# Graph attention, layer 0: the common maximum is subtracted ahead of the exponentials, and the vector engine's order changes

## What was changed

The score minus the item's own maximum, later multiplied by an exponential factor per item, becomes the score minus the common running maximum `last_max`, so the multiplication after the exponentials, its factor and half of the shrink argument are gone. The subtraction now stands behind the two scans of `maxima`. `maxima` of the next batch moves ahead of the weighing of item 3, `carry_on` behind that of item 1. Item 3 now shares the product buffer of item 2, and so waits for item 2's sum in place of item 1's; item 1 waits for item 1 of the batch before in place of item 3.

```diff
-                shrink_arg = sb(f"shrink_arg_{tag}", [P, 2, L, B + 1], fp32, ph)
-                shrink = [sb(f"shrink_{tag}{b}", [P, 2, L, B + 1], fp32, ph) for b in range(2)]
+                shrink_arg = sb(f"shrink_arg_{tag}", [P, L, B + 1], fp32, ph)
+                shrink = [sb(f"shrink_{tag}{b}", [P, L, B + 1], fp32, ph) for b in range(2)]
...
-                PROD = (0, 1, 2, 1)
+                PROD, FREED = (0, 1, 2, 2), (1, 2, 4, 7)
...
                         V.tensor_scalar(im, im, LOW, None, ALU.max)
                         dve.drain()
-                        V.tensor_tensor(sc[b][:, :, :, :], sc[b][:, :, :, :], bc(im, 2, S),
-                                        ALU.subtract).then_inc(scored, 1)
...
                         V.tensor_tensor_scan(flat(last_max)[:, ::-1], lifts[:, 1:][:, ::-1],
                                              flat(run_max[:, :, :])[:, ::-1], 0.0, ALU.add, ALU.max)
+                        dve.drain()
+                        V.tensor_tensor(sc[b][:, :, :, :], sc[b][:, :, :, :],
+                                        bc(last_max[:, :, 1:B + 1].rearrange("p l u -> p u l"), 2, S),
+                                        ALU.subtract).then_inc(scored, 1)
                         dve.wait_ge(shr_ok, k + 1)
-                        V.tensor_tensor(shrink_arg[:, 0, :, 1], run_max[:, :, 0], lift[:, :, 1], ALU.add)
-                        V.tensor_copy(shrink_arg[:, 0, :, 2:B + 1], lift[:, :, 2:B + 1])
+                        V.tensor_tensor(shrink_arg[:, :, 1], run_max[:, :, 0], lift[:, :, 1], ALU.add)
+                        V.tensor_copy(shrink_arg[:, :, 2:B + 1], lift[:, :, 2:B + 1])
                         dve.drain()
-                        V.tensor_tensor(shrink_arg[:, 1, :, 1:B + 1], item_max[:, :, 1:B + 1], last_max[:, :, 1:B + 1],
-                                        ALU.subtract)
-                        V.tensor_tensor(shrink_arg[:, 0, :, 1], shrink_arg[:, 0, :, 1], last_max[:, :, 1],
+                        V.tensor_tensor(shrink_arg[:, :, 1], shrink_arg[:, :, 1], last_max[:, :, 1],
                                         ALU.subtract).then_inc(shr_arg, 1)
 
                     def weigh(k, b, u):
 
-                        dve.wait_ge(summed, k * B + u + 1 + (2 if u % 2 else 0))
+                        dve.wait_ge(summed, k * B + FREED[u])
...
                         dve.wait_ge(kept, k * B + B)
-                        V.tensor_tensor(sc[b][:, :, :, :], sc[b][:, :, :, :],
-                                        bc(shrink[b][:, 1, :, 1:B + 1].rearrange("p l u -> p u l"), 2, S), ALU.mult)
                         V.tensor_copy(item_z[:, :, 0:1], run_z[1 - b][:, :, B:B + 1])
-                        dve.drain()
...
                             weights(k, b)
                             weigh(k, b, 0)
+                            weigh(k, b, 1)
                             carry_on(k, b)
-                            weigh(k, b, 1)
                             weigh(k, b, 2)
                             if ahead:
                                 scores(i + b, 1 - b)
+                                maxima(k + 1, 1 - b)
                             weigh(k, b, 3)
-                            if ahead:
-                                maxima(k + 1, 1 - b)
```

More of the change, by code:

```diff
@@ L1003, in shrinks @@
                         act.wait_ge(shr_arg, k + 1)
-                        A.activation(shrink[b][:, :, :, :], shrink_arg[:, :, :, :], ACT.Exp).then_inc(shr_ok, 1)
+                        A.activation(shrink[b][:, :, :], shrink_arg[:, :, :], ACT.Exp).then_inc(shr_ok, 1)
                     def lay_slots(b, i):
@@ L1038, in pass_on @@
                         A.activation(carry[u % 2][:, :], sums[b][u - 1][:, 0:T * D], ACT.Copy,
-                                     scale=shrink[b][:, 0, 0, u + 1:u + 2]).then_inc(passed_on, 1)
+                                     scale=shrink[b][:, 0, u + 1:u + 2]).then_inc(passed_on, 1)
                     with act.Fori(0, n) as i:
@@ L1174, in carry_on @@
                                         sums[1 - b][B - 1][:, 0:T * D].rearrange("p (l c) -> p l c", c=C),
-                                        bc(shrink[b][:, 0, :, 1], 2, C), ALU.mult).then_inc(carried, 1)
+                                        bc(shrink[b][:, :, 1], 2, C), ALU.mult).then_inc(carried, 1)
                     def weights(k, b):
@@ L1189, in weights @@
                         V.tensor_tensor_scan(run_z[b][:, :, :].rearrange("p l u -> p (l u)"),
-                                             shrink[b][:, 0, :, :].rearrange("p l u -> p (l u)"),
+                                             shrink[b][:, :, :].rearrange("p l u -> p (l u)"),
                                              item_z[:, :, :].rearrange("p l u -> p (l u)"), 0.0, ALU.mult, ALU.add
@@ L1199, in _ @@
                     V.memset(lifts[:, :], -BIG)
-                    V.memset(shrink_arg[:, :, :, :], LOW)
+                    V.memset(shrink_arg[:, :, :], LOW)
                     V.memset(tile[1][:, :], NT)
```

## The computation

```python
def _L0_gnn_ref(x, edge_index, edge_types, W, att_vectors, confounder_probs, edge_importance, bias):
    ...
    xt = jnp.einsum('ni,tio->tno', x, W)
    xj = xt[et, src].reshape(-1, H, C)
    xi = xt[et, dst].reshape(-1, H, C)
    x_cat = jnp.concatenate([xi, xj], axis=-1)
    scores = jnp.einsum('ehd,khd->ehk', x_cat, att_vectors)
    scores = jax.nn.leaky_relu(scores, negative_slope=0.2)
    pk = jax.nn.softmax(confounder_probs)
    alpha = jnp.einsum('ehk,k->eh', scores, pk)
    seg = et * N + dst
    m = jax.ops.segment_max(alpha, seg, num_segments=n_seg)
    a = jnp.exp(alpha - m[seg])
    denom = jax.ops.segment_sum(a, seg, num_segments=n_seg)
    alpha_n = a / denom[seg]
    msg = (xj * alpha_n[..., None]).reshape(-1, H * C)
    msg = msg * edge_importance[et][:, None]
    out = jax.ops.segment_sum(msg, dst, num_segments=N)
    return out + x @ W[0] + bias
```

## The kernel as it stood

| | |
|---|---|
| time before, median of 3 runs | 10037.34 us (10007.45 to 10052.33) |
| the profiled execution | 10051.11 us, span 10049.4 us |
| layer 0's loop of batches (56 batches) | about 453 to 2020 us of the span |
| in that stretch, 1567 us: PE / DVE / ACT / POOL busy | 1115.84 / 1150.77 / 368.88 / 950.31 us |
| mean granted TensorE clock in it | 0.85 |

### One profiled run, no edit

How to read it: one execution, slowest core, us unless ns; L and a number is a source line. 1 busy time by engine, 2 the same in 40 slices (tenths; PEclk the granted TensorE clock), 3 DMA queues, 4 the chain that set the end, 5 groups by cost and what they waited for, 6 DMA issues and landing times. The chain is left out here.

```text
span 10049.4 us, 82503 instructions
## 1 busy us (share of the span) xinstructions
PE 4598.4 (46%) x14536; PEld 2828.6 (28%) x14536; DVE 5052.1 (50%) x11741; ACT 1624.2 (16%) x3231; POOL 5845.7 (58%) x5427
## 2 busy tenths in 40 slices
PE   6277677732332322222222225566666666444442
PEld 5122232222222222221222212233333333333332
DVE  6377787755555544444444444444444443333333
ACT  1322222221111211111211112111111112000002
POOL 2465665526665466665466552555555634888885
PEclk8688888855555655555655555777777786555555
DMA  2422222432222222222222221444444431333335
GB/s 68 125 55 56 54 61 53 53 105 86 82 86 84 71 82 87 87 87 84 77 86 87 84 86 59 122 126 123 125 127 121 130 82 23 36 36 36 36 36 100
DMA packets 658399, 804.99 MB, mean 80 GB/s; under 512 B 289378, under 2 KB 496661, under 8 KB 657174
## 3 DMA queue, kind: packets, MB, share of 16 engines
q0 software_dynamic: 317424, 531.92, 24.8%
q1 hardware_dynamic: 340902, 272.29, 8.8%
HBM read 575.15 MB, written 228.61 MB: 80 GB/s over the span
## 5 line engine op out<-in xcount | busy, mean ns | idle before, releaser
L1788 POOL DMA_INDIRECT big<-table_layer,slot_records_L x2400 | 2328.5, 970 | 1637.3 <-DMA slot_records_L<-slot_records 885.6
L1807 PE MATMUL own_ps_L<-of_tile_L,big 50*128 50x16 f32 x1224 | 284.2, 370 | 2825.8 <-DVE fade_L L1892 2733.8
L2429 POOL DMA_INDIRECT sums_by_source<-msg,to x800 | 1254.6, 1568 | 260.7 <-issue 238.2
L983 POOL DMA_INDIRECT big<-table_layer,idx_L x912 | 970.3, 1064 | 638.4 <-DVE h L1160 321.4
L2066 PE MATMUL ps<-big,w 128*128 128x512 f32 x1792 | 946.9, 678 | 334.7 <-ACT big L2085 267.4
L1807 PEld LDWEIGHTS own_ps_L<-of_tile_L,big 50*128 50x128 f32 x1224 | 272.1, 325 | 2901.4 <-issue 2887.0
L2035 POOL DMA_INDIRECT big<-table_layer,rec_m x904 | 880.8, 974 | 275.4 <-issue 271.7
L2122 DVE SCALAR_TENSOR_TENSOR big<-ps,nbb,big 128x128 f32 x1792 | 546.0, 346 | 952.8 <-remote 678.2
L1074 PE MATMUL sums_L<-h,ident 128*128 128x512 f32 x1344 | 704.3, 673 | 333.2 <-DVE h L1160 184.7
L1914 DVE TENSOR_TENSOR_SCAN big<-h,products_L 128x1122 f32<-128x1122 f32 x300 | 747.6, 2492 | 25.1 <-issue 0.5
L2371 PE MATMUL psM<-h,same 128*128 x1600 | 412.7, 439 | 646.4 <-issue 646.4
(11 more groups left out here) (443 smaller groups left out, 7488.0 us busy)
## 6 DMA issues: line engine op xcount, KB each, us to landing
hidden_edge_parts<-big SPq DMA_DIRECT2D x72, 768.0 KB
hidden_edge_parts<-big SPq DMA_DIRECT2D x72, 640.0 KB
big<-table_layer,slot_records_L POOLq DMA_INDIRECT x2400
h<-in_edges SPq DMA_DIRECT2D x75, 384.0 KB
h<-in_edges SPq DMA_DIRECT2D x72, 320.0 KB
table_layer<-xr SPq DMA_DIRECT2D x49, 298.0 KB
big<-table_layer,idx_L POOLq DMA_INDIRECT x912
big<-table_layer,rec_m POOLq DMA_INDIRECT x904
```

Of the source, the lines that this page charges most:

```text
L983: G.indirect_dma_start(out=g[b][:, u, s, :], out_offset=None, in_=table, in_offset=bass.IndirectOffsetOnAxis(ap=at, axis=0)).then_inc(gath ...
L1788: G.indirect_dma_start(out=ring[b][:, s, :], out_offset=None, in_=tab1_d[l], in_offset=bass.IndirectOffsetOnAxis(ap=fl[q][:, at + s, R_POS ...
L1807: last = PE.matmul(own_ps[:, c * SLOTS:(c + 1) * SLOTS], own1T[:, c * P:(c + 1) * P], of_tile[b % 2][:, :], start=True, stop=True)
L2429: G.indirect_dma_start(out=sum_d[s], out_offset=bass.IndirectOffsetOnAxis(ap=to[u][:, s:s + 1], axis=0), in_=msg[u][:, s, :], in_offset=No ...
```

## Timing with the edit

Change in run time: +0.41%.

The changed kernel takes 10083.01 us (median of 24 runs, 10065.34 to 10104.7), the kernel before in the same number of runs 10042.22 us (9984.16 to 10069.11): ratio 1.0041, interval 1.003 to 1.0052. It is slower by 0.4%, where 9982 us, 0.6% faster, had been forecast.

What follows compares the result with a forecast made beforehand. VectorE was taken to set the pace in undisturbed layer 0 batches, TensorE's loop after the change. Between gains of about 25 us (31 batches gaining, 25 losing) and about 110 us it took 55 us: 9982 us, range 9925 to 10050.

Steps and rivals of the forecast that it cites:

- the multiplication by the item factor: VectorE in layer 0: this 0.6 us multiplication goes away, part of 3 us a batch taken away at first.
- the wait for the shrink factors: VectorE in layer 0: its 0.5 us idle time until ScalarE's shrink factors are there goes, covered by item 3's weighing.
- VectorE's wait ahead of the carry: VectorE idles 1.8 us until TensorE has summed item 3; most of it goes, covered by the weighing of item 1.
- undisturbed batch: Layer 0 batch where VectorE sets the pace, period 24.2 us; forecast to gain 0.9 to 2.4 us, not 3.
- TensorE's loop: Item 3 needs item 2's sum: 20.4 us on TensorE plus 2.5 us of weighing, 22.9 us, or about 21.6.
- The higher figure: TensorE's loop of 22.9 us, a little over 23 with handing over, where item 3 runs at the lower clock (6.70 us).
- the second figure: TensorE's loop of about 21.6 us, where the clock recovers earlier, as in 5.19 us after 2.85 us idle.
- The sum: Layer 0: 31 batches gain 1.6 us, 25 lose 1 us, about 25 us; with TensorE's clock kept up, about 110; 55 taken.
- the 24.2 us one that was priced: The undisturbed layer 0 batch, from one item-factor multiplication at 1256.68 us to the next at 1280.84, VectorE setting the pace.
- disturbed batches: Some 25 layer 0 batches starting with a long ScalarE stop, 284 us together; sums late, a loss near 1 us expected.
- The way named to the other side: Disturbed batches: TensorE idles 2.5 us, lower clock spreads; 4 us lost in 25 against 30 gained, 10110 us; slower 0.10.

## Review

### Why the prediction was wrong

The main cause: in most batches of layer 0 the time is set by a ring of waits through GpSimd, and the change makes nearly every late sum hold up the next gather. GpSimd issues a row of 16 gathers in 20.4 us. One of TensorE's sums, finished meanwhile, is seen by the engines that wait for it only about 2.4 us after the last of them, and the next row waits for what follows from that sum. In the changed kernel item 3's weighing waits for item 2's sum, and the sum that is seen late is mostly item 1's (37 of 40; before, 27 of 31 were item 2's). So handing on (0.7 us), a product on TensorE (2.1 us) and the weighing (2.5 us) stand in a row behind it. With what lies between them that is 6.1 us from the late sum to the next gather, for 35 of the 40; before, 14 of 31 had such a row behind them (6.6 us), and 15 held no gather up for more than 1 us. So 37 of 55 batches settle at 28 to 30 us, where before 11 did. Layer 0's loop got 31 us longer in the profiled executions, the kernel 41 us in the medians (ratio 1.0041).

Point by point:

- The prediction first took away the multiplication by the item factor, the wait for the shrink factors and most of VectorE's wait ahead of the carry. That was right. With half of the gathers left out of both kernels, and so no late sum, the changed one's loop is 102 us shorter, 1.9 us a batch, inside the forecast 0.9 to 2.4 us an undisturbed batch. The 0.5 us wait for the shrink factors is gone in the changed one, and VectorE's waits ahead of the carry fall from 32 to 11 us.
- It then held TensorE's loop, 22.9 us with item 3's eight products at the lower clock (6.70 us) or about 21.6 us with an early recovery, to be the new floor. The higher figure was wrong. With half of the gathers the changed kernel's batches take 21.8 us where item 3's products take 5.39 us, close to the second figure, but 37 of 55 take 20.6 or 20.7 us. In such a batch those products took 3.70 us, and VectorE, busy for 278 of 300 us, sets the pace. The prediction had no term for an item 3 at nearly full speed.
- The sum, 31 batches that gain 1.6 us and 25 that lose 1 us, is the step that failed. It took a batch of 24 us as the typical one and the rest as that batch plus an accident, and put the loss of the rest at 1 us without working out what stands behind a late sum. The mean before was 28.0 us (1542 us in 55 periods) and only 11 periods were like the 24.2 us one that was priced. There were neither 31 clean batches to gain in nor 25 that lose a fixed 1 us. What was measured is that 37 of 55 batches took 28 to 30 us, where 11 had, and that the mean rose to 28.6 us. The waits of the kernel before had a sign of it: ScalarE waited 221 us without a releaser ahead of handing on, and that has no place in the sum.
- It said that in disturbed batches item 3 can no longer be weighed ahead of item 2's sum. That was right, and it is the part that turns the gain around, but only in company. With the old product buffers put back, the rest of the change runs at 9981 us, ratio 0.9939. With the shared buffer alone in the kernel before it runs at 10016 us, ratio 0.9972. Two parts that gain apart lose together, so pricing each by itself could not have given the sign.
- The way named to the other side had the right direction, a loss in the disturbed batches, at 10110 us. Its mechanism, that idle TensorE spreads the lower clock to the items behind, is a small part: the granted clock of the stage went from 0.85 to 0.81, and in the 29 us batch one product of the ring took 2.08 us in place of 1.02. But each of the three sets of eight products behind item 3's took 3.60 us there, and the time goes into the 8.3 us for which a finished sum is not seen.

That late sums come with the gathers is shown: with 8 gathers a batch in place of 16 there is none, in either kernel, and the changed kernel's loop falls from 1573 to 1158 us. In the changed kernel with all gathers, the 8 batches that hold GpSimd's pause at every 112th gather have none either. Whether it is the unbroken row of gathers, their number or the data that they move is not separated. That the loads of own rows cause the late sums of the changed kernel is ruled out: without them 41 stay. In the kernel before they have a share: without them its late sums fell from 31 to 23 and it ran 0.9% faster. Why in the changed kernel it is item 1's sum that falls into the late stretch, and in the kernel before item 2's, is open; no run moved the sums against the gathers by themselves.

### What to carry to other kernels

Before pricing a change by one clean period of a loop, divide the loop's time by its periods and list them: a short period can be paid for by the next one. If the clean one is shorter than the mean, find what the others wait for and where the change stands in that ring. A buffer shared by neighbouring items is cheap while the sum that frees it comes on time, and puts every delay of that sum ahead of the next producer. Try the parts of a change of order one by one: here the same arithmetic with the old buffers was 1.0% faster than the whole change (9981 against 10083 us).

### What the runs showed of the hardware

- While GpSimd issues indirect gathers back to back (one each 1.26 us), other engines can be held up with no instruction of theirs to blame. In the changed kernel TensorE's finished sum was seen 8.3 us late, and SyncE took 14.5 us to issue four loads that need 3.6 us in other batches. They ended 2.4 and 2.7 us after the last gather of the row. In a row of 27 gathers VectorE stood for 6.2 us ahead of an instruction that waits for no other engine. With 8 gathers a batch, at most 7 of them in a row, no late sum appeared in 55 batches of it. It is not one gather in flight that does it, since several sums of each batch come on time among them.
- The end of the row is the usual moment of release, not the only one: 38 of the changed kernel's 40 late sums were seen 1.4 to 2.7 us after the last gather had ended, but in the kernel before 11 of 31 were seen while a gather ran or up to 0.2 us after one.
- In the changed kernel GpSimd's gathers paused for 2.1 to 4.9 us, with no releaser, every 112 gathers. The batch with the pause took 21.5 to 23.0 us and the one behind it 29.9 to 38.7 us. What the pause is, no run here tells.
- The Trainium skill, "SBUF — State Buffer", section "Who interferes with whom", has one contention between engines alone, that of VectorE and GpSimd for their shared port pair, and says that TensorE and ScalarE never wait on anyone. By that, gathers issued by GpSimd would not hold up TensorE or ScalarE. This trace shows TensorE's sum 8.3 us late; whether the matmul, the signal that it is done or something else that the engines share is held, no run here tells.
- TensorE's clock: in the changed kernel with half of the gathers, where the mean grant was 0.97, eight products took 5.39 us after an idle time of 2.67 us in one batch and 3.70 us after 2.67 us in the next; in the kernel before they took 6.70 us after 3.41 us. The idle time just before does not settle the clock by itself.
